# Three instead of two table blocks looked up by TensorE at the start of a field-pair interaction tower, with TensorE fed zeros first and the tables on ScalarE's queue

**Profiler page.** The page is one execution under the profiler, slowest core; times in us unless marked ns, Lnnn a source line. Parts: engine busy times, 40 slices in busy tenths (PEclk is TensorE's granted clock), DMA queues, the critical chain, the costliest instruction groups (busy, mean ns, idle before and its releaser), DMA issues.

```text
span 637.5 us, 11868 instructions
## 1 busy us (share of the span) xinstructions
PE 614.6 (96%) x4856; PEld 322.2 (51%) x4856; DVE 457.9 (72%) x413; ACT 70.6 (11%) x156; POOL 458.6 (72%) x386
## 2 busy tenths in 40 slices
PE   4899999999999999999999998999999999999997
PEld 2566676677567677677533333333333333333443
DVE  3477777877776787787777787889998999980000
ACT  0211100002102101101111010110100100001112
POOL 6777777777777777777777778969898999980000
PEclk9999999999999999999999999999999999999999
DMA  8334344444333443444633432313131311400000
GB/s 260 76 110 112 110 111 129 113 121 118 107 113 96 123 132 109 112 125 111 158 83 101 109 102 62 96 45 94 41 96 42 95 63 42 152 1 8 1 0 1
DMA packets 33076, 58.66 MB, mean 92 GB/s; under 512 B 9784, under 2 KB 9920, under 8 KB 32896
## 3 DMA queue, kind: packets, MB, share of 16 engines
q1 hardware_dynamic: 19584, 42.94, 21.7%
q0 software_dynamic: 9984, 10.24, 7.5%
q10 hardware_dynamic: 3456, 4.72, 2.8%
HBM read 52.89 MB, written 0.00 MB: 83 GB/s over the span
## 4 chain that ended last, share of the span: by engine, by line
PE 51%; POOL 35%; issue 11%; DVE 1%; DMA 1%; POOLq 0%; ACT 0%; DVEq 0%
POOL raw L395 31%; PE prod L455 28%; PE zsum L479 12%; PE prod L499 5%; POOL y L402 4%; PE turned L433 2%; PE prod L518 2%; DVE y L657 1%; PE turned L499 1%; PE zsum L499 1%; PE prod L462 1%; PE turned L518 1%; DMA raw<-tbl,idx 0%; DMA idx<-ids 0%; POOLq L259 0%
## 5 line engine op out<-in xcount | busy, mean ns | idle before, releaser
L657 DVE TENSOR_TENSOR y<-prod,emb 128x1024 f32<-128x1024 f32 (+1 forms) x390 | 440.7, 1190 | 101.7 <-PE prod L455 101.4
L395 POOL DMA_INDIRECT raw<-tbl,idx x312 | 295.1, 946 | 97.9 <-issue 94.5
L455 PE MATMUL prod<-emb,kw 64*128 64x256 f32 (+1 forms) x2280 | 359.1, 458 | 0.5 <-DVE y L657 0.3
L455 PEld LDWEIGHTS prod<-emb,kw 64*128 64x128 f32 x2280 | 210.2, 186 | 132.5 <-issue 75.1
L402 POOL TENSOR_TENSOR y<-y 128x1024 f32<-128x1024 f32 x70 | 163.3, 2364 | 14.4 <-DVE y L657 14.3
L479 PE MATMUL zsum<-y,cst 128*32 128x256 f32 (+1 forms) x2060 | 166.0, 435 | 5.2 <-POOL y L402 2.7
L479 PEld LDWEIGHTS zsum<-y,cst 128*32 128x32 f32 x2060 | 61.3, 109 | 96.7 <-DVE y L657 45.4
L582 ACT COPY diag<-turned 64x256 f32<-64x256 f32 (+1 forms) x59 | 25.9, 439 | 320.4 <-PE turned L433 298.6
L499 PE MATMUL prod<-z,raw 128*128 128x512 f32 x72 | 31.4, 595 | 0.0
L599 ACT COPY z<-zsum 128x256 f32<-128x256 f32 (+1 forms) x21 | 9.3, 444 | 196.0 <-PE zsum L479 189.3
L433 PEld LDWEIGHTS turned<-cst,raw 128*128 128x128 f32 x156 | 16.3, 141 | 27.8 <-issue 24.2
(11 more groups left out here) (27 smaller groups left out, 45.0 us busy)
## 6 DMA issues: line engine op xcount, KB each, us to landing
kw<-kstream SPq DMA_DIRECT2D x117, 320.0 KB
raw<-tbl,idx POOLq DMA_INDIRECT x312, 2.7
emb<-emb ACTq DMA_DIRECT2D x72, 64.0 KB, 2.4
raw<-w SPq DMA_DIRECT2D x1, 1600.0 KB, 7.0
y<-hot_tables SPq DMA_DIRECT2D x2, 512.0 KB, 7.5
hot_idx<-hot_ids SPq DMA_DIRECT2D x1, 512.0 KB, 6.1
w_sb<-w SPq DMA_DIRECT2D x1, 512.0 KB
z_rest<-z SPq DMA_DIRECT2D x32, 8.0 KB
```

The lines of the kernel that those rows point to most:

```text
L395: pool.indirect_dma_start(raw[:, slot, i, EMBED * f:EMBED * (f + 1)], None, tables[field], bass.IndirectOffsetOnAxis(ap=idx[:, t, field:fi ...
L455: last = pe.matmul(acc[:, f, to], w[rows, :], emb_of[rows, kept(h, n), cols], start=True, stop=True, tile_position=(EMBED * f, 0))
L657: dve.tensor_tensor(y[:, v % Y_RING, :, used].rearrange("p f (k c) -> p f k c", k=two), prod[v % PRODS][:, :, used].rearrange("p f (k c) - ...
```

**Starting point.**

| | us |
|---|---|
| median of three runs | 639.46 |
| profiled execution, own time | 639.3 |
| its span, first to last instruction | 637.5 |
| PE busy | 614.6 |
| POOL busy | 458.6 |
| VectorE busy | 457.9 |
| ScalarE busy | 70.6 |

**Task.**

```python
e = jnp.stack([tbl_0[ids[:, 0]], ..., tbl_39[ids[:, 39]]], axis=1)      # 1024 x 40 x 64
z = jnp.einsum('bpk,epk,bpe->bp', e[:, row], L0_rec_kernel, e[:, col])  # 780 pairs
h = jnp.concatenate([z, dense_ctx], axis=1)                             # 796 wide
h = jnp.maximum(h @ W_top1 + b_top1, 0.0)                               # 512
h = jnp.maximum(h @ W_top2 + b_top2, 0.0)                               # 256
y = h @ W_top3
```

**Change tried.** A third block, block 2 with the fifth and sixth table of 1000 rows, is looked up by PE in 256 columns as blocks 0 and 1 are, and POOL gathers from block 3 on. The third look-up has its own ids (`more_ids_in`), its own table (`more_in`), its own compares of 512 columns and its own bank, `prod[2]`'s second half; it comes right after the first two, where the turn of block 2 was.

VectorE first fills 512 columns with zeros (`warm`), and PE multiplies these five times into `prod[0]` before it looks anything up. PE waits for the constants only before the turn of block 3. The row numbers of the compares are an input of their own (`hot_row`).

The tables are issued from ScalarE's queue: those of the first four fields in four pieces of two table pieces each, then those of the third block in one. SP's order becomes: all ids, row numbers, broadcast ids of the first two blocks, broadcast ids of the third, constants, pair matrices. The broadcast ids, the zeros and the tables lie in `z`, the 0/1 matrices still in `y`.

```diff
-HOT, HOT_TILES = 4, 8
+HOT, HOT_TILES, WARM = 6, 8, 5
+HOT_COLS = [slice(0, 1024), slice(1024, 1536)]
...
+        hot_idx = z[:, 0, 0:3, :].rearrange("p g c -> p (g c)").bitcast(I32)
+        warm = z[:, 0, 3, :]
...
+        def bank_of(b):
+            return (turned[:, :], zsum[:, :], prod[PRODS - 1][:, 1, :])[b]
...
         def _(sp):
             sp.dma_start(idx[:, :, :], ids.rearrange("(t p) f -> p t f", p=P)).then_inc(idx_in, 16)
-            sp.dma_start(hot_idx[:, :], hot_ids.partition_broadcast(P)).then_inc(hot_ids_in, 16)
+            sp.dma_start(hot_row[:, :], hot_numbers).then_inc(hot_ids_in, 16)
+            sp.dma_start(hot_idx[:, HOT_COLS[0]], hot_ids[HOT_COLS[0]].partition_broadcast(P)).then_inc(hot_ids_in, 16)
+            sp.dma_start(hot_idx[:, HOT_COLS[1]], hot_ids[HOT_COLS[1]].partition_broadcast(P)).then_inc(more_ids_in, 16)
             sp.dma_start(cst[:, :], consts).then_inc(const_in, 16)
-            for i in range(2):
-                tiles = slice(HOT_TILES // 2 * i, HOT_TILES // 2 * (i + 1))
-                sp.dma_start(hot_rows[:, tiles, :, :], hot_tables[:, tiles, :, :]).then_inc(hot_in[i], 16)
...
         def _(pe):
-            pe.wait_ge(const_in, 16)
+            pe.wait_ge(warm_ready, 1)
+            for _ in range(WARM):
+                pe.matmul(prod[0][:, 0, :], warm[:, 0:P], warm, start=True, stop=True)
             def look_up(blocks):
+                half = blocks[0] // 2
+                if half:
+                    pe.wait_ge(more_in, 16)
                 for t in range(HOT_TILES):
-                    if t % (HOT_TILES // 2) == 0:
-                        pe.wait_ge(hot_in[t // (HOT_TILES // 2)], 16)
-                    pe.wait_ge(onehot_ready, t + 1)
+                    if half == 0 and t % 2 == 0:
+                        pe.wait_ge(hot_in[t // 2], 16)
+                    pe.wait_ge(onehot_ready, HOT_TILES * half + t + 1)
...
                 pe.wait_ge(emb_ready, blocks[0])
+                if blocks[0] == HOT // 2:
+                    pe.wait_ge(const_in, 16)
...
         def _(act):
+            for i in range(HOT_TILES // 2):
+                act.dma_start(hot_rows[0][:, 2 * i:2 * i + 2, :, :], hot_tables[:, 2 * i:2 * i + 2, :, :]).then_inc(hot_in[i], 16)
+            act.dma_start(hot_rows[1], more_tables).then_inc(more_in, 16)
...
         def _(dve):
-            dve.wait_ge(hot_ids_in, 16)
-            dve.wait_ge(const_in, 16)
-            for t in range(HOT_TILES):
-                dve.tensor_scalar(onehot[:, t, :], hot_idx[:, :], hot_row[:, t:t + 1], None, ALU.is_equal
-                                  ).then_inc(onehot_ready, 1)
+            dve.memset(warm, 0.0).then_inc(warm_ready, 1)
+            dve.wait_ge(hot_ids_in, 16 * 2)
+            for half, cols in enumerate(HOT_COLS):
+                if half:
+                    dve.wait_ge(more_ids_in, 16)
+                for t in range(HOT_TILES):
+                    dve.tensor_scalar(onehot[half][:, t, :], hot_idx[:, cols], hot_row[:, t:t + 1], None, ALU.is_equal
+                                      ).then_inc(onehot_ready, 1)
```

More of the change, by code:

```diff
@@ L252, in last_batch, with build @@
     return max(j for j, batch in enumerate(BATCHES) if VISITS[batch[0]][0] == part and group_of(VISITS[batch[0]][1][0]) == g)
-def build(nc, dense_t, ids, hot_ids, hot_tables, tables, w1, b1, w2, b2, w3, kstream, kstream4, consts, out):
+def build(nc, dense_t, ids, hot_ids, hot_tables, more_tables, hot_numbers, tables, w1, b1, w2, b2, w3, kstream, kstream4, consts, out):
     F32, I32 = mybir.dt.float32, mybir.dt.int32
@@ L264, in sem @@
             return ctx.enter_context(nc.semaphore(name))
-        cst = sb("cst", [P, P + SEL + 32 + SELQ + 32 + HOT_TILES])
+        cst = sb("cst", [P, P + SEL + 32 + SELQ + 32])
+        hot_row = sb("hot_row", [P, HOT_TILES])
         ident = cst[:, 0:P]
         sel = cst[:, P:P + SEL + 32]
-        selq = cst[:, P + SEL + 32:P + SEL + 32 + SELQ + 32]
-        hot_row = cst[:, P + SEL + 32 + SELQ + 32:]
+        selq = cst[:, P + SEL + 32:]
         idx = sb("idx", [P, HALVES * TPH, FIELDS], I32)
@@ L276, in build @@
         y = sb("y", [P, Y_RING, 2, HALF])
[L278 to L281, removed]
+        onehot = [y[:, 0:HOT_TILES, :, :].rearrange("p t f c -> p t (f c)"),
+                  y[:, HOT_TILES:3 * HOT_TILES // 2, :, :].rearrange("p (t s) f c -> p t s (f c)", s=1).rearrange(
+                      "p t s (u c) -> p (t s u) c", u=2)]
         z = sb("z", [P, HALVES, GROUPS, HALF])
+        hot_idx = z[:, 0, 0:3, :].rearrange("p g c -> p (g c)").bitcast(I32)
+        warm = z[:, 0, 3, :]
+        hot_rows = [z[:, 1, at:at + fields, :].rearrange("p g c -> p (g c)").rearrange("p (t f d) -> p t f d",
+                                                                                      t=HOT_TILES, f=fields)
+                    for at, fields in ((0, 4), (4, 2))]
         z_rest = sb("z_rest", [P, HALVES, HALF])
@@ L303, in build @@
         hot_ids_in = sem("hot_ids_in")
-        hot_in = [sem(f"hot_in{i}") for i in range(2)]
+        more_ids_in = sem("more_ids_in")
+        more_in = sem("more_in")
+        warm_ready = sem("warm_ready")
+        hot_in = [sem(f"hot_in{i}") for i in range(HOT_TILES // 2)]
         onehot_ready = sem("onehot_ready")
@@ L406, in _ @@
         def _(pe):
-            pe.wait_ge(const_in, 16)
+            pe.wait_ge(warm_ready, 1)
+            for _ in range(WARM):
+                pe.matmul(prod[0][:, 0, :], warm[:, 0:P], warm, start=True, stop=True)
             def look_up(blocks):
+                half = blocks[0] // 2
+                if half:
+                    pe.wait_ge(more_in, 16)
                 for t in range(HOT_TILES):
-                    if t % (HOT_TILES // 2) == 0:
-                        pe.wait_ge(hot_in[t // (HOT_TILES // 2)], 16)
-                    pe.wait_ge(onehot_ready, t + 1)
+                    if half == 0 and t % 2 == 0:
+                        pe.wait_ge(hot_in[t // 2], 16)
+                    pe.wait_ge(onehot_ready, HOT_TILES * half + t + 1)
                     for b in blocks:
                         for f in range(2):
-                            cols = slice(256 * (2 * b + f), 256 * (2 * b + f + 1))
-                            last = pe.matmul((turned, zsum)[b][EMBED * f:EMBED * (f + 1), 0:256],
-                                             hot_rows[:, t, 2 * b + f, :], onehot[:, t, cols], start=(t == 0),
+                            cols = slice(256 * (2 * (b % 2) + f), 256 * (2 * (b % 2) + f + 1))
+                            last = pe.matmul(bank_of(b)[EMBED * f:EMBED * (f + 1), 0:256],
+                                             hot_rows[half][:, t, 2 * (b % 2) + f, :], onehot[half][:, t, cols], start=(t == 0),
                                              stop=(t == HOT_TILES - 1), tile_position=(0, EMBED * f))
@@ L570, in save_block @@
             def save_block(b, at):
-                bank, at = (zsum, 0) if b == 1 else (turned, at)
+                bank, at = (bank_of(b), 0) if b < HOT // 2 else (turned, at)
                 part, n = divmod(b, BLOCKS)
@@ L704 @@
     w3[:, :, 0] = a["W_top3"].reshape(-1, P).T
-    consts = np.zeros((P, P + SEL + 32 + SELQ + 32 + HOT_TILES), np.float32)
+    consts = np.zeros((P, P + SEL + 32 + SELQ + 32), np.float32)
     consts[:, 0:P] = np.eye(P, dtype=np.float32)
@@ L710 @@
         consts[32 * r:32 * r + 32, P + SEL + 32 + SELQ + r] = 1.0
-    consts[:, P + SEL + 32 + SELQ + 32:] = np.arange(P * HOT_TILES).reshape(P, HOT_TILES)
-    hot_tables = np.zeros((HOT, P * HOT_TILES, EMBED), K.dtype)
+    hot_numbers = np.arange(P * HOT_TILES, dtype=np.float32).reshape(P, HOT_TILES)
+    all_hot = np.zeros((HOT, P * HOT_TILES, EMBED), K.dtype)
     for i, f in enumerate(SMALL):
-        hot_tables[i, 0:TABLE_ROWS[f]] = a[f"tbl_{f}"]
+        all_hot[i, 0:TABLE_ROWS[f]] = a[f"tbl_{f}"]
     def chunks(w, n):
@@ L724 @@
         "hot_ids": np.ascontiguousarray(a["ids"][0:256, SMALL].T).reshape(-1),
-        "hot_tables": np.ascontiguousarray(hot_tables.reshape(HOT, P, HOT_TILES, EMBED).transpose(1, 2, 0, 3)),
+        "hot_numbers": hot_numbers,
+        "hot_tables": np.ascontiguousarray(all_hot[0:4].reshape(4, P, HOT_TILES, EMBED).transpose(1, 2, 0, 3)),
+        "more_tables": np.ascontiguousarray(all_hot[4:].reshape(2, P, HOT_TILES, EMBED).transpose(1, 2, 0, 3)),
         "w1": w1,
@@ L740 @@
     out = nc.dram_tensor("out", (BATCH, 1), mybir.dt.float32, kind="ExternalOutput").ap()
-    build(nc, h["dense_t"], h["ids"], h["hot_ids"], h["hot_tables"], [h[f"tbl_{f}"] for f in ORDER], h["w1"], h["b1"], h["w2"],
+    build(nc, h["dense_t"], h["ids"], h["hot_ids"], h["hot_tables"], h["more_tables"], h["hot_numbers"], [h[f"tbl_{f}"] for f in ORDER], h["w1"], h["b1"], h["w2"],
           h["b2"], h["w3"], h["kstream"], h["kstream4"], h["consts"], out.rearrange("b o -> o b"))
```

**Predicted.** PE and POOL bound the kernel together, tied by the ring. Row waits 1.05 plus ring room 1.3 less first product 0.05 gave 2.3 us off 639.3: 637.0, as median of runs 637.1; range 635.2 to 640.4 us.

**After the run.** The edit hardly moved the run time (-0.49%).

The changed kernel takes 636.55 us (median of seven runs, 636.45 to 638.88) against 639.87 us (seven runs of before beside it): ratio 0.9951, 95% interval 0.9936 to 0.9965, 3.1 us or 0.5% faster. The prediction was 637.1 us. The profiled execution took 636.45 us with a span of 634.7 us, against 639.3 and 637.5, so 2.8 us less span. The traces are compared with that one execution of before; times are compared with runs of before on the same chip, whose medians lie between 639.87 and 640.52. Executions of one kernel, before's too, differ by up to 2.6 us, the longer ones mostly at a mean granted clock of 0.994 to 0.997 instead of 0.999 or 1.000, for a reason that these runs leave open; that of before's profile is among its shortest, so a gain by the runs can come out up to 1.6 us larger than by the traces.

A forecast was written before the change was run, and what follows sets the result against it.

The forecast's parts named there:

- POOL and the ring: POOL's gathers: four fewer take 5.0 us off POOL, but the 12-slot ring passes only PE's gain plus 1.3 us.
- 1.3 us of room: Turn of blocks 28 and 29 before block 40's gathers: POOL can be early by PE's gain plus 1.3 us.
- some 2.7 us before this shrinks: POOL's start, first gather waiting for the ids' table: may be some 2.7 us late before the 2.35 us sum shrinks.
- The wait that was to show near 190: Sign in POOL's timeline near 190 us: POOL was to wait there for a turn.
- Waits for rows: PE near 31 and 51 us: both waits for gathered rows go, 1.05 us together, as rows come 5 us sooner.
- PE's lead: PE ahead of the batch sum: 1.05 us from two waits for rows, less 0.05 for the first product at 21.5.
- Landing of the broadcast ids: Start of the look-ups: ids land at 8.72, ends 6.2 and 11.9; compare at 8.83, first look-up at 9.7.
- 0.86 us of crowding: Transfers at the start: tables moving beside the broadcast ids delay their landing by 0.86 us, from 7.86 to 8.72.
- Zeros: PE before the look-ups: ten records, 4.4 at the lower level, done at 7.5; level then kept, worth 1.8 us.
- A: Rival at the look-ups: PE's higher level isn't there when they begin; price 1.8, gain 0.5, 638.8 us; chance 0.18.
- B: Rival at VectorE's first wait: tables delay ids to 11.9 (3.2 later), then PE goes cold (1.8); 642.1 us; chance 0.13.
- C: Rival on POOL's chain: it is the bound and gives all it lost, 5.0 us; 634.3 us; chance 0.12.

The follow-up runs named there:

- e1: Changed kernel without the zeros that PE multiplies ahead of the look-ups: 638.61 us, ratio 0.9967.
- e3: Changed kernel, but ScalarE waits for the ids' table to land before it issues the hot tables: 640.42 us, ratio 1.0002.
- e8: Changed kernel with all five pieces of tables issued on SP's queue behind the constants, none by ScalarE: 637.03 us, ratio 0.9943.
- e5: Changed kernel with 13 instead of 12 slots in the ring of gathered rows: 636.84 us, ratio 0.9947.
- the second one: Trace of the changed kernel, unaltered, run once more beside two others: 638.29 us, ratio 0.9965.
- e9: As e8 (tables on SP's queue), with 13 slots in the ring of gathered rows: 635.54 us, ratio 0.9925.
- e4: As e3 (ScalarE waits for the ids' table), with 13 slots in the ring of gathered rows: 639.04 us, ratio 0.9980.
- e2: Changed kernel with only blocks 0 and 1 looked up, block 2 gathered again; zeros and ScalarE's queue stay: 642.52 us, ratio 1.0033.

**Why the prediction was right, and which of its steps missed.**

*Time.* 637.1 forecast, 636.55 measured; a gain of 2.3 forecast, 2.8 in the trace and 3.1 by the runs.

*POOL and the ring.* "1.3 us of room" at the turn of 28 and 29: e1, e3 and e8, where the ring stopped POOL, show 1.37, 1.36 and 1.36 us. One more place, blocks 24 and 25, stops POOL as well (171.56 in e8), first in time but no further back in effect. In the changed kernel itself two limits coincide: the ring allows 1.50 + 1.36 = 2.86, and POOL's own path gives 5.0 for four gathers, less 1.7 for the late start, less 0.4 for first gathers that took up to 1.28 us, also 2.9. The prediction left the late start open ("some 2.7 us before this shrinks"); 2.1 of it was used. So the ring alone did not set this time, and that both limits gave the same was luck: a 13th slot alone (e5) gained nothing. The wait that was to show near 190 doesn't show: the row says 0.30, the ordinary gap.

*Waits for rows.* Both went in this trace, and one came back in part in the second one (0.33 us). The mis-sized term is PE's lead, 1.0 in the sum. It was 1.50 at the turn of 28 and 29: 0.19 from the first product (forecast -0.05), 0.16 from the turn before 26 us and 1.15 from the two waits (forecast 1.05); through the ring that let the end be 0.5 us better than forecast. It was 1.94 at the last products ahead of the sum: 0.44 more from a wait at 319.30 for ScalarE's copy of `zsum`, 0.36 us before and none after, which I had not counted. From the timelines of PE before and after:

```profile
319.30 1.06 PE L479 MATMUL zsum<-y,cst 128*32 128x256 f32 x12 [0.36 <-ACT z L599]
```

```profile
317.36 1.06 PE L500 MATMUL zsum<-y,cst 128*32 128x256 f32 x12
```

That second part gains nothing at the end; it is why 1.23 us of wait is left at the sum and not 0.85.

*Landing of the broadcast ids.* 8.5 (forecast 8.72), a hit whose reason no run shows. The sum put 0.86 us of crowding by the tables on them. With the tables out of the way they landed at 8.5 (e8) and 7.5 (e9), with all of them beside at 8.5 to 9.0 (four traces): one order of transfers alone varies by 1.0 us, so such a crowding is neither shown nor excluded, and the hit may be luck. What the second queue cost for certain fell on the ids' table, 1.6 us, which the sum had only as a bound. The Trainium skill, "DMA: Bandwidth & Descriptors", section "Issuing engines are not separate DMA queues", holds that queues interleave on the same engines and a second one saves issue time only; e8, with the changed kernel's gain on one queue, agrees.

*Zeros.* The level was kept and worth 1.9 us (forecast 1.8). When it rose was off: seven of ten records ran at the lower level in the changed kernel, the rows of weights lying 0.85 us apart up to 6.74, against 4.4 forecast, so PE was done near 9.0 and not 7.5. It cost nothing, as the first look-up came at 9.57.

*The rivals.* A (no level) was the size of e1, 0.7 us of span left against 0.5 forecast. B's second half came about in e4: the tables late, a gap of 4.02 us and steps of 0.85 again. The tables' issue did not stand behind ScalarE's load (0.75 against 3.24), which had spoken against B. C's 5.0 us need what e9 nearly has, POOL early by 4.5 with nothing in its way, and then PE stops at 4.4.

**What to carry to other kernels.**

Where two engines feed each other through a ring, ask of each how early it could be at every meeting point, and take the later; an engine's saving arrives only up to the ring's room, and one slot (2 KB a partition) was worth 1.4 us in e3 against e4, and nothing in e5, where POOL's late start set the same limit. A small transfer on which a whole engine's stream hangs belongs alone at the head of the queues: 1.5 MB beside it cost its 160 KB 1.6 us, more than the second queue was seen to give. The chain of waits names one branch of a tie; before taking its share as the gain, look how busy the other engine is beside it.

**What the runs showed of the hardware that I had not expected.**

The rise of PE's level came at different points of the same ten records. The weight loads ahead of the zeros, in the changed kernel and with a 13th slot (e5):

```profile
5.89 0.34 PEld L423 LDWEIGHTS prod<-z 128*128 128x128 f32 x1 [0.52 <-issue]
6.74 0.34 PEld L423 LDWEIGHTS prod<-z 128*128 128x128 f32 x1 [0.52 <-issue]
7.56 0.19 PEld L423 LDWEIGHTS prod<-z 128*128 128x128 f32 x1 [0.48 <-issue]
7.99 0.19 PEld L423 LDWEIGHTS prod<-z 128*128 128x128 f32 x1 [0.24 <-issue]
```

```profile
4.18 0.34 PEld L423 LDWEIGHTS prod<-z 128*128 128x128 f32 x1 [0.52 <-issue]
4.97 0.19 PEld L423 LDWEIGHTS prod<-z 128*128 128x128 f32 x1 [0.45 <-issue]
5.40 0.19 PEld L423 LDWEIGHTS prod<-z 128*128 128x128 f32 x1 [0.24 <-issue]
```

Loads 0.85 us apart belong to the lower level, 0.43 to the higher (the granted clock stands at 1.00 in 4 to 8 us of the changed kernel all the same): the rise came near 7.3 us in the one and near 4.9 in the other, though both began at 1.46. Gaps are as uneven. After 2.24 us (e5) and 2.55 (e3) PE went on at the higher level; after 2.97 in e2 and 4.02 in e4 it did not, as the timeline of PE in e4 shows (granted clock 0.62 in 12 to 16 us):

```profile
11.70 1.12 PE L437 MATMUL turned<-y,z 128*64 128x256 f32 x4 [4.02 <-DMA z<-hot_tables]
12.61 1.06 PE L437 MATMUL zsum<-y,z 128*64 128x256 f32 x4
13.46 1.06 PE L437 MATMUL turned<-y,z 128*64 128x256 f32 x4
```

So a wait of PE for another engine can cost more than its length: in e2, 1.4 us on top of 2.97.
